# Down projections in runs of four, silu and h by halves, and half of the results mixed straight from PSUM

**Profiler page.** The page is one execution under the profiler, slowest core; times in us unless marked ns, Lnnn a source line. Parts: engine busy times, 40 slices in busy tenths (PEclk is TensorE's granted clock), DMA queues, the critical chain, the costliest instruction groups (busy, mean ns, idle before and its releaser), DMA issues.

```text
span 495.8 us, 8254 instructions; the slowest of 8 cores (491.3 to 495.8 us)
## 1 busy us (share of the span) xinstructions
PE 393.0 (79%) x2102; PEld 292.0 (59%) x2102; DVE 347.6 (70%) x466; ACT 260.5 (53%) x364; POOL 208.1 (42%) x206
## 2 busy tenths in 40 slices
PE   0000001998998999999989999999899999999994
PEld 0000001997765776696757776976577677667762
DVE  2578866947688699928786996176959955654555
ACT  0010000258567476636785766367666666666663
POOL 6000000050000268736357576154656674366664
PEclk9999999999999899999999999999999999999999
DMA  8999899650004708606614460084050508405420
GB/s 233 284 321 324 293 269 320 186 131 3 0 1 111 159 2 201 156 18 140 163 50 113 100 147 18 9 175 102 2 146 20 130 20 179 104 16 131 113 52 16
DMA packets 12844, 61.46 MB, mean 124 GB/s; under 512 B 2816, under 2 KB 5504, under 8 KB 10624
## 3 DMA queue, kind: packets, MB, share of 16 engines
q1 hardware_dynamic: 10992, 59.01, 45.1%
q10 hardware_dynamic: 1808, 1.93, 1.6%
HBM read 54.91 MB, written 3.61 MB: 118 GB/s over the span
## 4 chain that ended last, share of the span: by engine, by line
PE 69%; DMA 13%; DVE 8%; issue 5%; ACT 4%; POOL 0%; SPq 0%; POOLq 0%; DVEq 0%; ACTq 0%
PE slot L1291 39%; PE ye L1330 18%; DMA amring<-in_x 13%; PE slot L1156 6%; DVE amall L770 3%; PE ye L1259 2%; ACT s L689 2%; PE ye L1225 1%; DVE h L1050 1%; ACT tokb L613 1%; DVE mstage L1050 1%; DVE tokb L946 1%; ACT toka L613 1%; PE ye L1235 1%; DVE prod L1074 0%
## 5 line engine op out<-in xcount | busy, mean ns | idle before, releaser
L1291 PE MATMUL slot<-toka,mw 128*128 128x392 f32 x576 | 206.7, 359 | 7.2 <-DVE h L1050 3.9
L1291 PE MATMUL slot<-tokb,mw 128*128 128x392 f32 x576 | 197.1, 342 | 0.0
L1050 DVE SCALAR_TENSOR_TENSOR h<-slot,b_sb,s 128x784 f32<-128x784 f32 x108 | 111.3, 1031 | 94.0 <-ACT s L689 89.4
L689 ACT ACTIVATE s<-slot,b_sb 128x784 f32<-128x784 f32 x144 | 131.9, 916 | 55.4 <-PE slot L1291 53.7
L1291 PEld LDWEIGHTS slot<-toka,mw 128*128 128x128 f32 x576 | 108.7, 189 | 56.3 <-issue 52.0
L545 POOL TENSOR_TENSOR acc<-acc,prod 128x392 f32<-128x392 f32 x70 | 74.9, 1070 | 141.0 <-DVE prod L1074 139.4
L1291 PEld LDWEIGHTS slot<-tokb,mw 128*128 128x128 f32 x576 | 109.0, 189 | 0.0
L1330 PE MATMUL ye<-h,w_sb 128*64 128x392 f32 x432 | 87.6, 510 | 0.2 <-ACT yes L701 0.2
L701 ACT ACTIVATE yes<-ye,b_sb 128x392 f32<-128x392 f32 x108 | 63.4, 588 | 41.5 <-PE ye L1330 38.1
L770 DVE TENSOR_REDUCE amall<-amring 128x1 f32<-128x1568 f32 x28 | 49.6, 1784 | 19.9 <-DMA amring<-in_x 19.7
L545 POOL TENSOR_TENSOR acc<-acc,pprod 128x392 f32<-128x392 f32 x54 | 57.9, 1072 | 11.0 <-POOL pprod L534 11.0
(11 more groups left out here) (111 smaller groups left out, 356.3 us busy)
## 6 DMA issues: line engine op xcount, KB each, us to landing
amring<-gates_d SPq DMA_DIRECT2D x32, 784.0 KB, 10.2
amring<-in_x SPq DMA_DIRECT2D x29, 784.0 KB, 8.6
out<-acc SPq DMA_DIRECT2D x16, 196.0 KB, 2.1
xin<-in_x SPq DMA_DIRECT2D x3, 784.0 KB, 6.7
q_oth<-q_own SPq DMA_DIRECT2D x6, 391.5 KB, 5.2
amring<-in_x SPq DMA_DIRECT2D x3, 392.0 KB, 6.2
mstage<-in_w ACTq DMA_DIRECT2D x1, 1152.0 KB, 7.8
amring<-in_x SPq DMA_DIRECT2D x2, 196.0 KB, 6.6
```

The costliest lines, as they stand in the source:

```text
L689: act.activation(s_sb[k % 2][:], g_slot(k)[:, :, 0:TN], ACT.Silu, bias=b13_sb[:, expert_of(k), 0:1]).then_inc(s_done, 1)
L1050: dve.scalar_tensor_tensor(h_sb[k % H_RING][:], u_slot(k)[:, :, 0:TN], b13_sb[:, expert_of(k), 1:2], s_sb[k % 2][:], ALU.add, ALU.mult).th ...
L1291: ins = pe.matmul(out[:, a, 0:TN], mw[:, expert_of(k), w, part, :], tok[par][a][:, tokens(k)], start=start, stop=not start)
```

**Timings so far.**

| | before |
|---|---|
| median of 3 runs (us) | 495.83 (495.5 to 496.43) |
| the profiled execution's own time (us) | 497.34 |
| its span, slowest core (us) | 495.8 |
| TensorE busy, share of the span | 393.0 us, 79% |
| VectorE busy | 347.6 us, 70% |
| ScalarE busy | 260.5 us, 53% |
| GpSimd busy | 208.1 us, 42% |
| chain that ended last: TensorE's share | 69% |

**Task.**

```python
x = conv(fake_quant(x), fake_quant(w)) + bias
t = group_norm(x)                                   # tokens x 64
gates = top-2 of softmax(t @ Wg), renormalised, else 0
h = silu(t @ w1[e] + b1[e]) * (t @ w3[e] + b3[e])    # per expert, 128 wide
ye = h @ w2[e] + b2[e]
out = x + sum_e gates[:, e] * ye[e] + shared_expert(t)
```

**Change tried.** Down projections are made in runs of four steps on every fourth step. Their first two results (places 0 and 1) go to the two banks of the slot that the next step's gate product will use, the others (places 2 and 3) to the two ye banks. On all steps but those with a run, silu and h are made in two halves of one bank each, with a semaphore count for each half. From the second image on, the results that GpSimd doesn't multiply (places 2 and 3, and the shared expert's) are no longer evicted by ScalarE: VectorE adds the bias and multiplies straight from PSUM. GpSimd multiplies places 0 and 1 of all images. ScalarE takes the deviation and the normalised input of the next image from VectorE, GpSimd the gain and shift, two multiplications of the top-2 search and three operations of the gates. The transposition of the gates goes from two fp32r parts to one fp32 matmul.

```diff
+TOP_ON_POOL, GATES_ON_POOL = (2, 9), (2, 3, 4)
+AT_TOP, AT_TANH = (22, 23, 24, 25, 26, 27, 27, 27, 27, 28, 29, 30), 28
-H_RING = 4
+RUN = 4
+H_RING = RUN + 1
+def place_of(k):
+    return (k + 1) % RUN
+def run_of(k):
+    return k + RUN - place_of(k)
 def downs(p, k):
-    if not batched(p, k):
-        return [(p, k - 2)] if k >= 2 else []
-    if k % 2 == 0:
+    if k % RUN != RUN - 1:
         return []
-    return [(p, m) if m >= 0 else (p - 1, m + STEPS) for m in (k - 3, k - 2)]
+    return [(p, m) if m >= 0 else (p - 1, m + STEPS) for m in range(k - RUN, k) if p or m >= 0]
+def halves(k):
+    return k % RUN != RUN - 1
-POOL_STEPS = [k for k in range(STEPS) if k >= TILES and expert_of(k) % 2 == 0]
+POOL_STEPS = [k for k in range(STEPS) if k >= TILES and place_of(k) < 2]
+def direct(p, k):
+    return p > 0 and not on_pool(p, k)
...
+        def down_bank(k):
+            place = place_of(k)
+            if place < 2:
+                return slot[2 * (run_of(k) + 1) % 3][:, place, :]
+            return ye[place - 2]
+        def times_rev(engine, n, j):
+            after(engine, n, 2 if j == 2 else 8)
+            engine.tensor_tensor(eq[:], eq[:], rev_b, ALU.mult).then_inc(top_link, 1)
...
+            def small(n, first, last):                       # GpSimd
+                if n > 1 and first <= AT_RSTD < last:
+                    std(n)
+                    affine(n)
+                for j in TOP_ON_POOL:
+                    if first <= AT_TOP[j] < last:
+                        times_rev(pool, n, j)
+                for j in GATES_ON_POOL:
+                    if first <= AT_GATES[j] < last:
+                        gate_values(pool, n, j)
             def body(p, prep):
-                for k in range(STEPS + LAG):
...
+                at = 0
+                for q, k in [(p - 1, STEPS - 1)] * (p > 0) + [(p, k) for k in range(TILES, STEPS - 1)]:
+                    now = mix_at(q, k) - STEPS * (p - q)
+                    if prep:
+                        small(p + 1, at, now)
+                    at = now
+                    if on_pool(q, k):
+                        gate(q, k)
+                    if not in_tail(q, k):
+                        add(q, k)
...
             def silu(p, k):
-                act.wait_ge(g_done, kk + 1)
...
+                for a in range(2) if halves(k) else [slice(0, 2)]:
+                    done = 2 * kk + (a + 1 if halves(k) else 2)
+                    act.wait_ge(g_done, done)
...
             def hidden(p, k):
...
+                for a in range(2) if halves(k) else [slice(0, 2)]:
+                    done = 2 * kk + (a + 1 if halves(k) else 2)
+                    dve.wait_ge(u_done, done)
+                    dve.wait_ge(s_done, done)
...
             def mix(p, par, k):
...
+                if straight:
+                    dve.scalar_tensor_tensor(out, down_bank(k)[:, 0:TN], b2_sb[:, e:e + 1], other, ALU.add, op
+                                             ).then_inc(mixed_v, 1)
+                else:
+                    dve.tensor_tensor(out, ye_sb[k % YE_RING][:], other, op).then_inc(mixed_v, 1)
...
             def up_g(p, k, par, conv_before):
...
+                for a in range(2):
+                    if (k >= 2 or not conv_before) and STEPS * p + k >= 2:
+                        pe.wait_ge(h_done, 2 * (STEPS * p + k - 2) + a + 1)
+                    if k % RUN == 0 and not (k == 0 and conv_before):
+                        wait_bank(pe, STEPS * p + k - 1 - RUN + a)
+                    up(g_slot(k), par, k, GATE, a).then_inc(g_done, 1)
```

More of the change, by code:

```diff
@@ L110 @@
                (_n, "var"): (_n - 1, AT_VAR if _n > 1 else FIRST_VAR), (_n, "route"): (_n - 1, AT_ROUTE),
-               (_n, "logits"): (_n - 1, AT_LOGITS), (_n, "gates"): (_n, 0)}
+               (_n, "logits"): (_n - 1, AT_LOGITS), (_n, "gates"): (_n, -1)}
 AUX_ORDER = sorted(AUX_AT, key=AUX_AT.get)
 def aux_before(p, k):
-    return sum(at < (p, k) for at in AUX_AT.values())
+    return sum(at <= (p, k) for at in AUX_AT.values())
 def aux_use(n, what):
     return AUX_ORDER.index((n, what))
+def place_of(k):
+    return (k + 1) % RUN
+def run_of(k):
+    return k + RUN - place_of(k)
 def mix_at(p, k):
[L129 to L137, removed]
+    if p == 0 and k < TILES:
+        return FIRST_SHARED[k]
+    if p == 0 and k < STEPS - 1:
+        at = max(run_of(k) + 1, FIRST_MIX + (k - TILES) * 3 // 4)
+        return at if at < STEPS else STEPS - 1 if k < STEPS - 3 else at - 3
+    return run_of(k)
 def downs(p, k):
-    if not batched(p, k):
-        return [(p, k - 2)] if k >= 2 else []
-    if k % 2 == 0:
+    if k % RUN != RUN - 1:
         return []
-    return [(p, m) if m >= 0 else (p - 1, m + STEPS) for m in (k - 3, k - 2)]
-POOL_STEPS = [k for k in range(STEPS) if k >= TILES and expert_of(k) % 2 == 0]
+    return [(p, m) if m >= 0 else (p - 1, m + STEPS) for m in range(k - RUN, k) if p or m >= 0]
+def halves(k):
+    return k % RUN != RUN - 1
+POOL_STEPS = [k for k in range(STEPS) if k >= TILES and place_of(k) < 2]
 V_TAIL = 4
@@ L158, in on_pool, with evict_count @@
 def on_pool(p, k):
-    return k in POOL_STEPS and not in_tail(p, k) and (p > 0 or expert_of(k) % 4 == 0)
+    return k in POOL_STEPS and not in_tail(p, k)
+def direct(p, k):
+    return p > 0 and not on_pool(p, k)
+EVICTED = [(p, k) for p in range(N_IMG) for k in range(STEPS) if not direct(p, k)]
+def evict_count(p, k):
+    return EVICTED.index((p, k)) + 1
 V_MIXES = [(p, k) for p in range(N_IMG) for k in range(STEPS) if not on_pool(p, k)]
@@ L317, in aux, with h_ring @@
         def aux(n, what):
-            p, k = AUX_AT[n, what]
-            return ye[1 if p < 0 else (k + 1) % 2]
+            return ye[1]
+        def down_bank(k):
[3 more added lines that the diff above has]
+            return ye[place - 2]
+        def h_ring(p, k):
+            return h_sb[(STEPS * p + k) % H_RING]
         def g_slot(k):
@@ L357, in conv_moe @@
         tl_done = sem("tl_done")
-        gn_link = sem("gn_link")
+        sq_done = sem("sq_done")
+        gain_done = sem("gain_done")
         dl_done = sem("dl_done")
@@ L383, in conv_moe, with wait_bank @@
         FIRST_LOW_W = 1
+        def wait_bank(engine, kk):
+            if kk < 0:
+                return
+            p, k = divmod(kk, STEPS)
+            if direct(p, k):
+                engine.wait_ge(mixed_v, mix_count(p, k))
+            else:
+                engine.wait_ge(ye_read, evict_count(p, k))
         def mixed(p, k):
@@ L391, in product, with over_e, after, gate_values @@
             return pprod if on_pool(p, k) else prod[routed(p, k).index((p, k)) % PROD_RING]
+        def over_e(a):
+            return a[:].unsqueeze(2).broadcast_to([RB, 2 * BLK, E])
+        rev_b = rev_sb[:].unsqueeze(1).broadcast_to([RB, 2 * BLK, E])
+        def after(engine, n, j):
+            if n or j:
+                engine.wait_ge(top_link, TOP_LINKS * n + j)
+        def times_rev(engine, n, j):
+            after(engine, n, 2 if j == 2 else 8)
+            engine.tensor_tensor(eq[:], eq[:], rev_b, ALU.mult).then_inc(top_link, 1)
+        def gate_values(engine, n, j):
+            if j == 2:
+                after(engine, n, 13)
+                engine.tensor_tensor(gt[:], oh1[:], over_e(p1), ALU.mult).then_inc(top_link, 1)
+            if j == 3:
+                engine.tensor_tensor(gr[:], oh2[:], over_e(p2), ALU.mult).then_inc(top_link, 1)
+            if j == 4:
+                after(engine, n, 15)
+                engine.tensor_tensor(gt[:], gt[:], gr[:], ALU.add).then_inc(gates_done, 1)
         def rounded_from(n):
@@ L461, in store, with gates_free @@
                 sp.dma_start(out[p, :, t * TN:(t + 1) * TN], acc[t][:]).then_inc(stored[t], 16)
+            def gates_free(p, t):
+                k = TILES + E * t + E - 1
+                v, g = [max(m for m in mixes if m <= (p, k)) for mixes in (V_MIXES, POOL_MIXES)]
+                sp.wait_ge(mixed_v, mix_count(*v))
+                sp.wait_ge(mixed_p, mix_count(*g))
             load_oth(1)
@@ L477, in body @@
                     load_gates(0, 0, 1)
+                gates_free(p, 0)
+                load_gates(p, par, 2)
                 store(p, 0)
-                load_gates(p, par, 2)
+                gates_free(p, 1)
+                load_gates(p, par, 3)
+                store(p, 1)
                 if ahead:
                     load_oth(p + 2)
-                store(p, 1)
-                load_gates(p, par, 3)
                 store(p, 2)
+                if p + 3 < N_IMG:
+                    sp.wait_ge(x_used, XH * (p + 3))
+                    load_x(p + 3)
                 if prep:
@@ L520, in std, with affine @@
                 pool.tensor_tensor(rstd[:], gvar[:], mhalf_sb[:], ALU.pow).then_inc(rstd_done, 1)
+            def affine(n):
+                pool.wait_ge(rstd_done, n + 1)
+                pool.wait_ge(th_done, tok_parts(n - 1, TILES, 1))
+                pool.wait_ge(xn_done, xn_parts(n - 1, TILES))
```

(191 more changed lines are left out.)

121 lines of the change are left out of this document (47 added, 74 removed).

**Predicted.** The prediction took the kernel to be bound by TensorE from 115 us on. Fewer down runs (9.8 us) and fewer waits (6 us) against new waits (8 us) gave 495.8 - 9.8 - 6 + 8 = 488 us, range 480 to 496.

**After the run.** Change in run time: +3.3%.

The changed kernel takes 512.3 us (511.79 and 512.79) where the kernel before takes 495.83 us: 1.0334 times as long, 95% interval 1.0313 to 1.0354.

A forecast was written before the change was run, and what follows sets the result against it.

The forecast's parts named there:

- 9.8 us saved by fewer down runs: On TensorE, down runs fall from 77 to 36; 41 switches at 0.24 us each go, 9.8 us.
- 6 us by fewer waits: On TensorE, most waits on h (3.9 us) and on late tokens before routing (3.6 us) go, say 6 us.
- 8 us of new waits: VectorE's waits for GpSimd, some 6 to 9 us, and borrowed banks, 1 us, entered as 8 us against the gain.
- the sum: Whole kernel: 495.8 - 9.8 - 6 + 8 = 488 us.
- The wait for GpSimd: Two small multiplications per image queue behind six long GpSimd operations; VectorE waits, 1.5 us twice per image, 6 to 9 us.
- The prediction's way to a slower kernel: VectorE waits for GpSimd 4 us or more per hand-over and in the first image: 499 us; chance of slower 0.12.
- The price of 1 us for the borrowed banks: Banks borrowed from the slots must be read before the next up matmuls, priced at 1 us.
- 0.42 us and four times 0.66 us: On TensorE, each down run costs a fixed 0.42 us and each down projection in it 0.66 us.
- The waits that were to go: On TensorE, most waits on h (3.9 us) and on late tokens before routing (3.6 us), say 6 us gained.
- the halves did free the slots in time: In four up-matmul steps in a row, each slot half comes free about 0.5 us earlier, expected to hold.

**Why the prediction was wrong.**

The prediction was 488 us, in a range of 480 to 496, from 9.8 us saved by fewer down runs and 6 us by fewer waits against 8 us of new waits. The time came out on the other side, 3.3% slower.

**The main cause was not in the sum.** The change moved the load of the next image's second gate tile ahead of the store of the last tile in the DMA queue. This is the step that failed: no term of the sum priced anything in that queue, as the prediction's new waits were all for GpSimd and for the borrowed banks. The first such store landed 10.1 us after its issue, the other two after 10.0 and 12.3; VectorE's first sum into the same accumulator waited for it, and TensorE for the PSUM bank which that sum reads: 13.3 us in three waits. With the store put back ahead of the load alone, the kernel took 492.85 us (one execution), about 22 us less than the changed kernel, by an estimate of 514.6 us from its ratio, beside the kernel before at 497.92. With nothing but that swap put into the kernel before, it went from 497.92 to 512.37 us.

**The wait for GpSimd was seen but mis-sized.** The prediction said that the two small multiplications of the top-2 search would stand behind six of GpSimd's long operations, that VectorE would stand still for them, and that this would cost 1.5 us each, 6 to 9 us in all. The mechanism is the one in the trace, but TensorE's waits on h ahead of down runs came to 12.8 us: 1.5 us twice in the first image, as estimated, but 2.0 to 2.9 us four times in the next two. Giving the two back to VectorE alone took the kernel to 501.03 us, about 13.5 us less than the changed kernel, half-clock stretches included. The prediction's way to a slower kernel, 4 us or more of waiting at every hand-over to GpSimd, was thus the wrong one: VectorE's longest such wait was 3.5 us, and these waits alone did not make the kernel slower, as the one with the store put back shows, which kept them and took 492.85 us. The price of 1 us for the borrowed banks was not reached by the banks themselves: with both faults taken out (the store put back and the two multiplications back on VectorE), no up matmul waits for a result in one of them. They only passed the late store's wait on to TensorE.

**The aftermath had no price.** After each of the three waits at the store TensorE worked at a granted clock below 1: 0.50 from 241 to 247 us, 0.64 from 345 to 349 and 0.91 to 352, 0.66 from 441 to 447. The 32 up matmuls behind the waits took 8.40, 7.50 and 7.45 us, where 32 at full clock take 5.95: 5.5 us in all. With the 13.3 us of waiting that makes 18.8 of the 22 us that putting the store back returned; another 2.1 us lie in the waits on h, which were 10.7 us with the store put back instead of 12.8. The waits for GpSimd have less of such an aftermath: the clock stayed at 1.00 behind those at 290 and 392 us and fell, to 0.72 and 0.64, behind those at 301 and 403.

**The saving by fewer runs was right; that the whole gain agrees is partly luck.** A run of four put 3.05 us between two up matmuls; 0.42 us and four times 0.66 us, as forecast, are 3.06. The waits that were to go did go: those of the up matmuls on h fell from 3.9 to 0.6 us, and those of routing on late tokens, 3.6 us, are gone. With both faults taken out, where no long wait gives the slots time, the former are 1.4 us: the halves did free the slots in time. That kernel took 482.43 us beside 497.92, a gain of 15.5 us where the two terms were 9.8 and 6. But other waits came in place of those that went, the longest of 2.5 us for the copy of the quantised input, and all waits in TensorE's lists from 115 us on fell only from 10.8 to 9.2 us. So some 4 us of the 15.5 came from something that the sum has no term for. In the traces it stands in the pace of the up matmuls: those that follow each other directly start 0.186 us apart on average, waits taken off, where the kernel before has 0.190, which over some 1100 of them is about 4 us. Why they do is not shown, and no run times the terms one by one.

**What to carry to other kernels.**

A queue's order is a dependency that no semaphore names: before moving a large load in a queue, ask who waits for the small transfer behind it, and issue the transfer that frees a buffer first. A transfer that nobody waits for may land late: the stores of an image's first two tiles landed after 8.8 to 11.5 us in the changed kernel, and no engine waited for them. Small operations should not be given to an engine that is behind by several long ones if an in-order engine on the critical path wants the answer within that lag; the lag, here up to 3.5 us, and not the operation's 0.7 us, is the price. When results are used straight from PSUM, a wait of the reader can become a wait of TensorE for the bank, and a long wait of TensorE can cost more than its length: here the clock fell in those of 3.5 to 5.8 us.

**What the runs showed of the hardware.**

A store of 196 KB issued at the same moment, 230.72 us, landed after 10.1 us behind two loads of 784 KB and after 3.5 us ahead of them. The Trainium skill, page "DMA: Bandwidth & Descriptors", section "Queues, rings and completion order", says that on each DMA engine the descriptors of one queue are taken in order; the two landings agree with that.

TensorE's granted clock fell to 0.50 in a wait of 3.97 us and stayed there up to 247 us, over 5 us into the work, so that a wait of 4 us cost about 6.4. Waits of 2.89 and 2.10 us left it at 1.00, but it fell, to 0.72 and 0.64, behind waits of 2.02 and 2.03 us, each some 8 us of work after one of the former: the length of a wait alone does not tell. In the kernel with both faults taken out the clock is 1.00 throughout the same stretch, 230 to 255 us.
